# Attention and spline stages of a four-layer graph network: two PSUM sets, the row shift on GpSimd, silu as one function

### What is the reference?

```python
# layer 2, per edge; h = relu(layernorm(x))
k = (x @ Wk.T + bk).reshape(N, H, dk)
q = (x @ Wq.T + bq).reshape(N, H, dk)
v = (x @ Wv.T + bv).reshape(N, H, dk)
qp = edge_weight[:, None, None] * rel_att[None]
att = ((q[dst] + qp) * k[src]).sum(-1) * inv_sqrt_dk
val = jnp.einsum('ehd,hdk->ehk', v[src], rel_msg)
...
# layer 4: _kan of the rows, then attention over the edges
base_out = jax.nn.silu(x) @ base_weight.T
spline_out = bases.reshape(N, -1) @ spline_weight.reshape(Fout, -1).T
return base_out + spline_out
...
x = x + _L1_gnn_ref(h, src, dst, edge_weight, ...)
...
x = x + _L3_gnn_ref(h, edge_index, ...)
```

### What was edited?

In the attention stage the variance root moves to ScalarE (`Sqrt`, then a reciprocal on VectorE), the add of the row shift moves from VectorE to GpSimd and onto the `x_src` rows, gathered and destination rows get three buffers in place of two, the transposes of the two sides go to two PSUM bank sets (the source side into that of the values), and each engine gets a new order, written out for all 28 groups in place of the hardware loop. VectorE sums group g+1 ahead of normalising g, and scores g-1. In `norm_rows`, still used by the first and the spline stage, three Newton steps become two steps of higher order (14 instructions become 11). In the spline stage silu is one ScalarE function; the tanh and the VectorE pass are gone, and the factor 0.5 leaves the weights.

```diff
-        steps.inc(v.tensor_scalar(m.w_kan[:, 0, :], base[:, :], 0.5, None, ALU.mult))
+        steps.inc(v.tensor_copy(m.w_kan[:, 0, :], base[:, :]))
...
-    half, y = work[:, 0, :], rstd
-    steps.inc(v.tensor_scalar(half, mean_var[:, :, 1], -0.5, -0.5 * EPS, ALU.mult, ALU.add))
-    steps.link(v.tensor_scalar(y, mean_var[:, :, 1], EPS, None, ALU.add))
-    steps.link(v.tensor_scalar(y.bitcast(I32), y.bitcast(I32), 1, None, ALU.logical_shift_right))
-    steps.link(v.tensor_scalar(y.bitcast(I32), y.bitcast(I32), -1.0, float(0x5f3759df), ALU.mult, ALU.add))
-    for _ in range(3):
-        steps.link(v.tensor_tensor(work[:, 1, :], y, y, ALU.mult))
-        steps.link(v.tensor_tensor(work[:, 1, :], work[:, 1, :], half, ALU.mult))
-        steps.link(v.scalar_tensor_tensor(y, work[:, 1, :], 1.5, y, ALU.add, ALU.mult))
+    scaled, power, y = work[:, 0, :], work[:, 1, :], rstd
+    steps.link(v.tensor_scalar(scaled, mean_var[:, :, 1], EPS, (64.0 / 9.0) ** 2, ALU.add, ALU.mult))
+    steps.link(v.tensor_scalar(y.bitcast(I32), scaled.bitcast(I32), -0.5, float(0x5f3759df), ALU.mult, ALU.add))
+    for step_scale in (1.0, 9.0 / 64.0):
+        steps.link(v.tensor_tensor(power, y, y, ALU.mult))
+        steps.link(v.scalar_tensor_tensor(power, power, step_scale, scaled, ALU.mult, ALU.mult))
+        steps.link(v.scalar_tensor_tensor(power, power, -10.0 / 3.0, power, ALU.add, ALU.mult))
+        steps.link(v.scalar_tensor_tensor(y, power, 5.0, y, ALU.add, ALU.mult))
     return v.scalar_tensor_tensor(shift, mean_var[:, :, 0], -1.0, y, ALU.mult, ALU.mult)
...
+        hg, xs, xd = some(3, "hg", [P, G, D]), some(2, "xs", [P, G, D]), some(3, "xd", [P, G, D])
+        h, ht = sb("h", [P, 2 * G, D]), sb("ht", [P, 2, G * D])
...
+        stats, mv, std = sb("stats", [P, 2 * G, 6]), sb("mv", [P, 2 * G, 2]), sb("std", [P, 2 * G])
+        rstd, shift = some(2, "rstd", [P, 2 * G, 1]), some(2, "shift", [P, 2 * G, 1])
...
-        turned_rows = turned[:, :, :].rearrange("p b c -> p (b c)")
+        turned_of = [turned[:, :, :].rearrange("p b c -> p (b c)")[:, 0:G * D], value[:, 0:G, :].rearrange("p g d -> p (g d)")]
...
+            def fetch(g):
+                if g >= 3:
+                    pool.wait_ge(s_h, 2 * (g - 3) + 2)
+                gather(pool, hg[g % 3], m.h0_table, m.src_idx[o], g, s_hg[g % 3])
+
+            fetch(0)
+            fetch(1)
+            for g in range(NG):
+                pool.wait_ge(s_xs[g % 2], 16 * (g // 2 + 1))
+                nc.gpsimd.tensor_tensor(xs[g % 2][:, :, :], xs[g % 2][:, :, :], m.shift0[:, :, :].to_broadcast([P, G, D]),
+                                        ALU.add).then_inc(s_base, 1)
+                if g + 2 < NG:
+                    fetch(g + 2)
...
+            def sums(g):
+                src, dst = hg[g % 3][:, :, :], xd[g % 3][:, :, :]
+                dve.wait_ge(s_hg[g % 3], 16 * G * (g // 3 + 1))
+                steps.inc(v.tensor_tensor(src, src, scale, ALU.mult))
+                dve.wait_ge(s_xd[g % 3], 16 * (g // 3 + 1))
+                v.tensor_tensor(dst, m.rows[:, group_of(g), :], dst, ALU.add).then_inc(s_x1, 1)
                 steps.wait()
-                steps.link(v.tensor_tensor(hg[slot][:, :, :], hg[slot][:, :, :], xs[slot][:, :, :], ALU.add))
-                steps.link(v.tensor_tensor(hg[slot][:, :, :], hg[slot][:, :, :], shift0, ALU.add))
+                dve.wait_ge(s_base, g + 1)
+                v.tensor_tensor(src, src, xs[g % 2][:, :, :], ALU.add).then_inc(s_sum, 1)
...
+            def moments(g):
                 dve.wait_ge(s_x1, g + 1)
                 for k in range(G):
-                    steps.inc(v.bn_stats(stats[:, k, :], hg[slot][:, k, :]))
-                    steps.inc(v.bn_stats(stats[:, G + k, :], xd[slot][:, k, :]))
-                steps.hold(m.passed)
+                    steps.inc(v.bn_stats(stats[:, G + k, :], xd[g % 3][:, k, :]))
+                dve.wait_ge(s_sum, g + 1)
...
+            def norm(g):
+                dve.wait_ge(s_std, g + 1)
+                if g >= 2:
+                    dve.wait_ge(s_h, 2 * (g - 2) + 2)
+                steps.link(v.reciprocal(rstd[g % 2][:, :, 0], std[:, :]))
+                v.scalar_tensor_tensor(shift[g % 2][:, :, 0], mv[:, :, 0], -1.0, rstd[g % 2][:, :, 0], ALU.mult, ALU.mult).then_inc(s_norm, 1)
...
-            turns(dve, body, steps, 2 * (3 + 2 * G + 2 * G + 13 + 9))
-            score(PAIRS - 1, 0)
-            score(PAIRS - 1, 1)
+            sums(0)
+            moments(0)
+            for g in range(NG):
+                if g + 1 < NG:
+                    sums(g + 1)
+                norm(g)
+                if g >= 1:
+                    score(g - 1)
+                if g + 1 < NG:
+                    moments(g + 1)
+            score(NG - 1)
...
+            def relu(g, side, rows):
+                if g >= 1:
+                    act.wait_ge(s_turned, 2 * (g - 1) + 2 - side)
+                for k in range(G):
+                    n = side * G + k
+                    ins = nc.scalar.activation(h[:, n, :], rows[:, k, :], ACT.Relu, bias=shift[g % 2][:, n, :], scale=rstd[g % 2][:, n, :])
+                ins.then_inc(s_h, 1)
+
+            def keep_turned(g, side):
+                act.wait_ge(s_turned, 2 * g + 2 - side)
+                if g >= 1:
+                    act.wait_ge(s_queries if side else s_values, g)
+                nc.scalar.activation(ht[:, side, :], turned_of[1 - side], ACT.Copy).then_inc(s_ht, 1)
...
+            for g in range(NG):
+                act.wait_ge(s_mv, g + 1)
+                nc.scalar.activation(std[:, :], mv[:, :, 1], ACT.Sqrt, bias=m.epsilon[:, 0:1]).then_inc(s_std, 1)
+                act.wait_ge(s_norm, g + 1)
+                relu(g, 1, xd[g % 3])
+                if g >= 1:
+                    keep_values(g - 1)
+                relu(g, 0, hg[g % 3])
+                keep_turned(g, 1)
+                keep_turned(g, 0)
+                keep_queries(g)
+            keep_values(NG - 1)
...
+            for g in range(NG):
+                for side in (1, 0):
+                    pe.wait_ge(s_h, 2 * g + 2 - side)
+                    if g >= 1:
+                        pe.wait_ge(s_q if side else s_val, g)
+                    for k in range(G):
+                        ins = nc.tensor.transpose(turned_of[1 - side][:, k * D:(k + 1) * D], h[:, side * G + k, :], m.ident[:, :])
+                    ins.then_inc(s_turned, 1)
+                pe.wait_ge(s_ht, 2 * g + 1)
                 for k in range(G):
+                    ins = nc.tensor.matmul(tile(turned, k, D + H), ht[:, 1, k * D:(k + 1) * D], m.w_query[:, :], start=True, stop=True)
                 ins.then_inc(s_queries, 1)
+                pe.wait_ge(s_ht, 2 * g + 2)
+                if g >= 1:
+                    pe.wait_ge(s_used, g)
                 for k in range(G):
+                    ins = nc.tensor.matmul(tile(key, k, D + 2 * H), ht[:, 0, k * D:(k + 1) * D], m.w_key[:, :], start=True, stop=True)
                 ins.then_inc(s_keys, 1)
+                for k in range(G):
+                    ins = nc.tensor.matmul(value[:, k, :], ht[:, 0, k * D:(k + 1) * D], m.w_value[:, :], start=True, stop=True)
+                ins.then_inc(s_values, 1)
...
-                dve.wait_ge(s_tanh, g + 1)
-                v.scalar_tensor_tensor(silu[:, :], silu[:, :], 1.0, ht[slot][:, :], ALU.add, ALU.mult).then_inc(s_silu, 1)
...
-                nc.scalar.activation(silu[:, :], ht[slot][:, :], ACT.Tanh, scale=0.5).then_inc(s_tanh, 1)
+                nc.scalar.activation(silu[:, :], ht[slot][:, :], ACT.Silu).then_inc(s_silu, 1)
```

More of the change, by code:

```diff
@@ L925, in body @@
                         sums(i * DEEP + (slot - 1), (slot - 1) % DEEP)
-            turns(dve, body, steps, DEEP * (3 * G + 13), count=FOURS)
+            turns(dve, body, steps, DEEP * (3 * G + 10), count=FOURS)
             sums(NG - 1, DEEP - 1)
@@ L1368, in sb, with some @@
             return ctx.enter_context(nc.sbuf_tensor("at_" + nm, shape, dt))
-        def two(nm, shape, dt=F32):
-            return [sb(f"{nm}{i}", shape, dt) for i in (0, 1)]
+        def some(count, nm, shape, dt=F32):
+            return [sb(f"{nm}{i}", shape, dt) for i in range(count)]
         def sem(nm):
@@ L1376, in attend @@
         o = BY_DST
-        hg, xs, xd = two("hg", [P, G, D]), two("xs", [P, G, D]), two("xd", [P, G, D])
-        h = sb("h", [P, 2 * G, D])
-        ht = two("ht", [P, 2, G * D])
+        hg, xs, xd = some(3, "hg", [P, G, D]), some(2, "xs", [P, G, D]), some(3, "xd", [P, G, D])
+        h, ht = sb("h", [P, 2 * G, D]), sb("ht", [P, 2, G * D])
         qk, few, dots = sb("qk", [P, G, D]), sb("few", [P, G, H]), sb("dots", [P, G, H])
-        stats, mv, rstd, shift = (sb(n, [P, 2 * G, w]) for n, w in (("stats", 6), ("mv", 2), ("rstd", 1), ("shift", 1)))
-        work = sb("work", [P, 2, 2 * G])
+        stats, mv, std = sb("stats", [P, 2 * G, 6]), sb("mv", [P, 2 * G, 2]), sb("std", [P, 2 * G])
```

(105 more changed lines are left out.)

### Where does the old version spend its time?

The page is one execution under the profiler, slowest core; times in us unless marked ns, Lnnn a source line. Parts: engine busy times, 40 slices in busy tenths (PEclk is TensorE's granted clock), DMA queues, the critical chain, the costliest instruction groups (busy, mean ns, idle before and its releaser), DMA issues. The chain is left out here.

```text
span 3575.8 us, 34242 instructions
## 1 busy us (share of the span) xinstructions
PE 1704.4 (48%) x7891; PEld 1169.4 (33%) x7891; DVE 2577.0 (72%) x7591; ACT 1107.9 (31%) x2159; POOL 2149.2 (60%) x1991
## 2 busy tenths in 40 slices
PE   0145001777000035666445344259946777775763
PEld 0033001555000035555422122036623444443653
DVE  6677787554787778888688888656638999994543
ACT  0000343222000035555322211034416777774000
POOL 6672775777687754444000177767737777760776
PEclk9998555888555557667656566555557888887555
DMA  8392442111677633333155122234434444440332
GB/s 349 107 385 58 109 106 71 40 39 40 210 273 277 232 119 103 104 115 110 57 215 195 35 87 86 71 112 149 142 81 123 106 107 121 106 107 17 93 97 72
DMA packets 169819, 449.44 MB, mean 126 GB/s; under 512 B 41712, under 2 KB 71925, under 8 KB 169698
## 3 DMA queue, kind: packets, MB, share of 16 engines
q1 hardware_dynamic: 90232, 246.47, 20.5%
q0 software_dynamic: 62720, 124.22, 14.0%
q10 hardware_dynamic: 16746, 77.48, 5.5%
HBM read 220.85 MB, written 231.72 MB: 127 GB/s over the span
## 5 line engine op out<-in xcount | busy, mean ns | idle before, releaser
L800 POOL DMA_INDIRECT out_x<-f_row,tail_idx x392 | 415.8, 1061 | 554.8 <-DVE f_row L1815 332.5
L792 POOL DMA_INDIRECT at_hg<-h_table,src_idx x196 | 219.5, 1120 | 246.9 <-ACT at_h L1518 185.9
L792 POOL DMA_INDIRECT dense_xd<-in_x,dst_idx x196 | 262.1, 1337 | 79.1 <-issue 60.9
L1552 PE MATMUL at_turned<-ident,at_h 128*128 128x128 f32 x392 | 96.9, 425 | 409.9 <-ACT at_h L1518 359.0
L2253 PE MATMUL kan_val<-kan_cube,w_kan 128*128 128x512 f32 (+1 forms) x672 | 276.3, 570 | 0.0
L800 POOL DMA_INDIRECT h_table<-t_d,tail_idx x196 | 222.2, 1134 | 74.2 <-issue 56.9
L792 POOL DMA_INDIRECT kan_ys<-out_x,src_idx x196 | 228.1, 1164 | 59.7 <-issue 59.7
L2064 POOL DMA_INDIRECT kan_hd<-d_rows,place_dst x196 | 223.0, 1138 | 60.0 <-issue 60.0
L792 POOL DMA_INDIRECT l_got<-wide_rows,edge_no x196 | 185.0, 944 | 114.9 <-issue 59.1
L792 POOL DMA_INDIRECT l_yd<-out_x,dst_idx x196 | 193.1, 985 | 69.7 <-issue 59.4
L1552 PEld LDWEIGHTS at_turned<-ident,at_h 128*128 128x128 f32 x392 | 75.4, 221 | 426.5 <-ACT at_h L1518 373.5
(11 more groups left out here) (448 smaller groups left out, 5849.5 us busy)
## 6 DMA issues: line engine op xcount, KB each, us to landing
bulk_rows<-in_x SPq DMA_DIRECT2D x55, 896.0 KB, 4.9
out_x<-bulk_rows ACTq DMA_DIRECT2D x55, 896.0 KB, 4.4
h_table<-more_zeros SPq DMA_DIRECT2D x36, 704.0 KB
h_table<-table_zeros SPq DMA_DIRECT2D x35, 704.0 KB
x_src<-l_got SPq DMA_DIRECT2D x28, 448.0 KB, 3.0
x_dst<-dense_xd ACTq DMA_DIRECT2D x28, 448.0 KB, 2.6
at_xs<-x_src SPq DMA_DIRECT2D x28, 448.0 KB, 4.0
at_xd<-x_dst SPq DMA_DIRECT2D x28, 448.0 KB, 4.9
```

Of the source, the lines that this page charges most:

```text
L792: pool.indirect_dma_start(out[:, k, :], None, table, bass.IndirectOffsetOnAxis(ap=idx[:, t:t + 1], axis=0)).then_inc(sem, 16)
L800: pool.indirect_dma_start(table, bass.IndirectOffsetOnAxis(ap=idx[:, t:t + 1], axis=0), rows[:, k, :], None, bounds_check=N - 1, oob_is_er ...
L1552: ins = nc.tensor.transpose(turned_rows[:, k * D:(k + 1) * D], h[:, side * G + k, :], m.ident[:, :])
```

### How fast was the old version?

| | |
|---|---|
| median of 3 runs | 3580.69 us (3577.72 to 3586.68) |
| profiled execution, its span | 3577.5 us, 3575.8 us |
| VectorE busy | 2577.0 us (72%) |
| GpSimd busy | 2149.2 us (60%) |
| TensorE busy | 1704.4 us (48%) |
| ScalarE busy | 1107.9 us (31%) |
| 1300 to 1700 us (attention), 400 us | VectorE 325.14, TensorE 245.70, ScalarE 209.00, GpSimd 182.16 us busy |
| 2700 to 3100 us (spline), 400 us | VectorE 364.14, GpSimd 317.41, ScalarE 309.53, TensorE 296.39 us busy |

### What was predicted before the run?

The prediction took ScalarE's loop to bound the attention turn at about 13.5 us, down from 16.8: 28 x (16.8 - 13.5) = 92 us, plus 8 us for the spline and first stages, giving 3480 us, range 3440 to 3525 us.

### What happened to the run time?

Run time went up by 0.82%.

The changed kernel takes 3611.19 us (median of 4 runs, 3606.11 to 3615.72) against 3582.9 us for the kernel before in the same comparison: ratio 1.0082, 95% interval [1.0062, 1.0101]. It is slower by 28 us where a gain of about 100 us was forecast.

A forecast was written before the change was run, and what follows sets the result against it.

The forecast's parts named there:

- about 12.3 us: Attention stage: GpSimd's work per turn, gathers with issue gaps 10.0 us plus the moved add at 2 to 2.5 us.
- the 13.5 us of ScalarE's loop: Attention turn: ScalarE's about 9.8 us of work plus a wait like the 3.71 us for queries, as new bound.
- the forecast had 92: Attention stage: gain in us from a turn falling from 16.8 to 13.5 us, over 28 turns.
- The prediction's slow case: Attention: GpSimd's add and VectorE's passes delay each other, 6 us more a turn, about 3650 us; slower by over 0.3%: 0.04.
- GpSimd sets the spline turn: Spline stage: GpSimd waits only for issue, one of two gathers taking 10.3 us of a turn near 20.7 us; little gain.
- the 8 us put on it and the first stage: Spline and first stages: 8 us gain put on both together, as GpSimd's idle time is mostly issue gaps.

### Why was the prediction wrong?

**The main cause.** The change moved the add of the row shift to GpSimd and put it behind seven gathers which themselves wait for a relu, while VectorE finishes the scale and shift for the next relu only after a sum that needs the add. So relu, gathers, add, sum, scale and shift, and relu again form one ring with a lap of 19.0 us in the trace, and the attention turn went from 16.8 to 18.8 us. With the add merely issued ahead of the gathers, nothing else altered, the kernel took 3457.57 us in place of 3611.19 us, and the turn 13.2 us. With GpSimd left as it was and the scale and shift moved ahead of the sum on VectorE, it took 3466.9 us. Cutting the ring at either place removes the loss, so the order is the cause and not the amount of work.

**The step that failed.** The prediction summed GpSimd's work, "about 12.3 us" a turn, found it below the 13.5 us of ScalarE's loop, and let it go. The work was no more than that, 11.0 us with the issue gaps; but a load that fits only says that the turn can't be shorter than it. The step that failed is the overlap: the moved add was taken to run beside the rest of the turn, and it ran in series with it. What had to be read was what the add stands behind in GpSimd's queue, and what stands behind VectorE's wait for it. Both are in the diff: `fetch(g + 2)` comes ahead of the add for g+1, with its wait on the relu of g-1, and `sums(g + 1)` ahead of `norm(g)`. The rows of the kernel before show one link of the ring, GpSimd's 185.9 us of waiting for the relu, which the prediction took off as free time; the other links came with the change, because before it GpSimd had only gathers there and VectorE finished the shift of a group ahead of the next group's sum.

**The size of the next bound was about right; that it is ScalarE's loop is not shown.** The prediction put the turn at 13.5 us from ScalarE's work of about 9.8 us plus its wait for the queries. In the last turn of the changed kernel, free of gathers and add, VectorE waits 5.07 us for ScalarE and the turn takes 13.05 us, so the loop alone is about that long. With the add issued early the turn is 13.2 us, but there VectorE is busy for 12.7 us of it, and with the shift back on VectorE the turn is 12.64 us; which of the two engines sets it was not tried. The range of 3440 to 3525 us holds the kernel with the add issued early, which takes 3457.57 us: its attention stage is 505.4 - 401.2 = 104 us shorter than before where the forecast had 92, and the spline stage gives some 11 us more.

**The way to lose that was named was the wrong one.** The prediction's slow case was that GpSimd's add and VectorE's passes delay each other by 6 us a turn. That case gave a turn of 19.5 us and 3650 us, and the measured 18.8 and 3611.19 us lie near it, but by luck: the loss came from the order. The two engines do collide, by about 2.2 us a turn once the add is issued early (last section), but with the add early on GpSimd the kernel took 3457.57 us and with the shift back on VectorE 3457.09 us: what the collision costs and what the move saves come out even in the time.

**The spline and first stages.** The prediction held that GpSimd sets the spline turn and that little would come of silu. With silu as one function alone the kernel took 3582.14 us against 3580.02 us, no gain, and VectorE's wait for the squares grew by 25 us. In the full change the spline stage did get 12 us shorter (618.9 to 607.3 us), beside the 8 us put on it and the first stage. GpSimd's gathers there took 12.4 us less (228.1 + 223.0 to 217.2 + 221.5 us), with the same issue gaps and next to no other wait, so they account for it. That stage also has the shorter root of `norm_rows`, and silu alone leaves the gathers at 229.3 + 223.1 us; whether the root does it alone or only together with silu was not tried. In the first stage the last shift started at 598.2 us before and 599.3 us after: no gain.

### What carries over to other kernels?

When work moves to an engine with time to spare, write down what it stands behind in that engine's queue, and whether any of that waits for something the moved work itself leads to; a ring through three engines that are all less than full sets the time by its lap, not by their loads. Engines that each wait about as long per turn, one for the next and the last for the first (here 8.2, 8.1 and some 7 us), are the sign of it, and the turns at the end of a loop, where one member of the ring is missing, show the time to be had. Issue what others wait for ahead of what waits, and take a pass off an engine only in a stage that this engine sets.

### What was not expected of the hardware?

While GpSimd's add runs, a small two-input pass of VectorE can be held until it ends. In the kernel with the add issued ahead of the gathers, the pass over 56 columns that takes a median of 216 ns in the changed kernel takes a median of 2394 ns, and ends just after the add (VectorE first, then GpSimd in the same turn; timeline, start and us):

```profile
1507.65 2.61 DVE L1499 TENSOR_TENSOR at_few<-at_few,scores 128x56 f32<-128x56 f32 x1
1510.19 0.19 DVE L1500 TENSOR_TENSOR at_dots<-at_dots,at_key 128x48 f32<-128x48 f32 x1
```

```profile
1508.08 2.10 POOL L1416 TENSOR_TENSOR at_xs<-at_xs,shift 128x896 f32<-128x896 f32 x1
```

The add ends at 1510.18 us and the VectorE pass at 1510.26 us. In the last three turns of the stage, where no add runs beside it, the pass takes 0.22 us, and with the shift back on VectorE its median is 217 ns. So moving a pass of 1.09 us off VectorE cost it about 2.2 us elsewhere (2394 - 216 ns), which fits with the shift back on VectorE being no slower. In the changed kernel the loss is hidden, since VectorE sits idle in wait for the add. The Trainium skill, "SBUF — State Buffer", section "SBUF: two separate sides", states that GpSimd and VectorE share a pair of SBUF ports as an exclusive lock, and that of a VectorE instruction with two SBUF inputs and a GpSimd one that reads SBUF the second to start is blocked whole. These rows agree with the length of the hold; its order they leave open, since in 18 of the 25 turns with an add the pass is recorded as starting 0.03 to 0.44 us ahead of the add, here while a gather still runs on GpSimd.

The gathers seem to be held likewise: in that kernel's trace the gather that starts at 1503.87 us, during VectorE's full-width sum (from 1503.68 us), takes 1.70 us, and those at 1505.88 and 1507.13 us take 0.94 us. All 27 gathers over 1.3 us from 1280 to 1620 us of that trace lie beside such a pass, but not every gather beside one is that long, so what decides it stays open.

GpSimd's add of 896 columns took 2.08 us where VectorE's took 1.09 us. The Trainium skill, "GPSIMD Engine Reference", section "Elementwise — side-by-side cycle accounting", gives 1.96 times for an add of two tensors at N=2048; 2.08 / 1.09 = 1.9 is close to it.
